# A gather, attention and normalisation kernel: dense steps among the packing passes, two more scatter buffers, and the softmax tables loaded by SP

### Which function is being tuned?

```python
# Z = x is (100000, 256); U is (4, 256, 16); Dmat is (256, 256); dst is sorted
ZU = jnp.einsum('nd,kdr->knr', Z, U)
zs = ZU[:, src, :]
zd = ZU[:, dst, :]
logits = (zs * zd).sum(-1) / scale
seg_max = jax.vmap(lambda l: jax.ops.segment_max(l, dst, num_segments=N))(logits)
exp_l = jnp.exp(logits - seg_max[:, dst])
seg_sum = jax.vmap(lambda e: jax.ops.segment_sum(e, dst, num_segments=N))(exp_l)
alpha = exp_l / (seg_sum[:, dst] + 1e-16)
weighted = alpha[..., None] * zs
agg = jax.vmap(lambda w_: jax.ops.segment_sum(w_, dst, num_segments=N))(weighted)
w = jax.nn.softmax(head_w)
ssa = jnp.einsum('k,knr,kdr->nd', w, agg, U)
Z_half = (1.0 - C) * Z + C * ssa
DZ = Z_half @ Dmat.T
residual = Z_half - DZ @ Dmat
grad_step = Z_half + ETA * (residual @ Dmat)
y = jax.nn.relu(grad_step - ETA * LAM)
out = _layernorm(x + y, axis=-1)
```

### What was edited?

Three dense steps stand after each of the first nine packing passes and six after each of the last two, where one stood after every second pass. A slot of x is taken again four steps after its block's store is issued, and no longer two. The store counts that are still open at the end are raised ahead of the last block's normalisation, but for the last two. The tables are loaded by SP and no longer by ACT, and those of a group's first chunk two places sooner. The score tiles xsT become the first two places of one tile xeT, whose other ten are xdT; once the scores are done they serve as the fourth and fifth stage of the scatter. The score matmuls take both ends of the edges in one instruction, 512 columns wide. In the prologue U and head_w are loaded by ACT, the second product of D moves ahead of U's transposes, and the load of src is waited for separately.

The diff, cut to its core; STAGES gives each brought-back chunk its stage, its number there, and the chunk before it. The lines left out make xeT and its views and the semaphores.

```diff
@@ -78,7 +78,7 @@
                 if t == BT - 1:
                     order.append(("S", b))
-                    free_at.append((done["step"] + 2, places[b][0]))
+                    free_at.append((done["step"] + 4, places[b][0]))
                     stored_at.append(done["step"])
...
@@ -110,8 +110,7 @@
     for k in range(11):
         order.append(("K", k))
-        if k % 2:
-            d()
+        d(3 if k < 9 else 6)
     for k in range(7):
...
@@ -155,7 +154,7 @@
             mid = [[("M", g, 1), ("M", g, 2)], [],
                    [("M", g, 3), ("M", g, 4)], [], [("M", g, 5), ("M", g, 6)], [], [("M", g, 7)], [("M", g, 8)],
-                   [("M", g, 9), ("M", g, 10)], [], [("M", g, 11), ("M", g, 12)], [("M", g, 13)], [], [("T", g * GC)]]
+                   [("M", g, 9), ("M", g, 10)], [], [("M", g, 11), ("M", g, 12)], [("M", g, 13), ("T", g * GC)]]
         dense(); after(); q(7); q(8); q(9)
...
@@ -166,18 +165,38 @@
     normalise(2 * BT)
     order.append(("D", NBLOCKS, 0))
+    for k in range(done["raised"], NBLOCKS - 2):
+        order.append(("G", k))
     order.append(("V", NBLOCKS - 1))
     order.append(("W", NBLOCKS - 1))
     tiles.extend((NBLOCKS - 1, t) for t in range(BT))
     for _ in range(BT // 2):
         normalise(1)
         normalise(1, "dve")
-    for k in range(done["raised"], NBLOCKS):
+    for k in range(NBLOCKS - 2, NBLOCKS):
         order.append(("G", k))
     return order, places
 ORDER, PLACES = schedule()
+
+
+def stages():
+
+
+    places, free, last = [], deque(range(XSB)), {}
+    for j in range(CHUNKS - RING):
+        if j == XSB + 2:
+            free.extendleft((XSB + 1, XSB))
+        s = free.popleft()
+        earlier, number = last.get(s, (None, 0))
+        places.append((s, number, earlier))
+        last[s] = (j, number + 1)
+        free.append(s)
+    return places
+
+
+STAGES = stages()
...
@@ -449,12 +477,7 @@
             sp.wait_ge(tail_set, 1)
             sp.dma_start(dst_i[0:Q - 1, EQ:EQ + 1], dst.rearrange("(q c) -> q c", q=Q)[1:Q, 0:1], allow_slow_non_contiguous=True).then_inc(i_in, 16)
-            sp.dma_start(hw[:, :], head_w.rearrange("(a k) -> a k", a=1).to_broadcast([P, K])).then_inc(h_in, 16)
-            for h in range(HALVES):
-                sp.dma_start(U_sb[:, h, :].rearrange("p (k r) -> p k r", k=K),
-                             U[:, h * P:(h + 1) * P, :].rearrange("k p r -> p k r")).then_inc(u_in, 16)
-            sp.dma_start(src_i[:Q, :], src.rearrange("(q c) -> q c", q=Q)).then_inc(i_in, 16)
-            sp.wait_ge(i_in, I_IN)
+            sp.dma_start(src_i[:Q, :], src.rearrange("(q c) -> q c", q=Q)).then_inc(s_in, 16)
...
@@ -474,6 +497,16 @@
                 sp.wait_ge(out_done[s], 16 * (number + 1))
                 sp.sem_inc(dense_done, 1)
+
+            def load_tables(i):
+                par = i % 2
+                sp.wait_ge(tab_out, TAB_OUT[i // GC])
+                free(sp, agg_done, i - 1)
+                for a, rows in ((1, BC[par][:, 0, :]), (0, Ac[par][:, :]), (2, BC[par][:, 1, :])):
+                    for w in range(2):
+                        cols = slice(i * CHUNK + w * HC, i * CHUNK + (w + 1) * HC)
+                        sp.dma_start(rows[w * F:(w + 1) * F, :], tab[a, :, cols].unsqueeze(1).to_broadcast([K, R, HC])
+                                     ).then_inc(tab_in[par], 16)
...
@@ -529,6 +562,8 @@
                                 sp.dma_start(tab[a, k, g * GS:SLOTS].rearrange("(t n) -> t n", n=P),
                                              ABC[k * GT:k * GT + LAST_GT, a, :]).then_inc(tab_out, 16)
+                elif it[0] == "T":
+                    load_tables(it[1])
                 elif it[0] == "P" and it[2] == 13:
...
@@ -582,24 +617,31 @@
                         ).then_inc(xd_in[r], 16)
+            def stage(s):
+                return XS[:, s, :, :] if s < XSB else xeT[:, s - XSB, :, :].rearrange("p h (a d) -> p (h a) d", d=D)
+
+            def bring(j):
+                s, number, earlier = STAGES[j]
+                pool.wait_ge(spill_out[j % RING], 16 * (j // RING + 1))
+                if earlier is not None:
+                    pool.wait_ge(scat_out[s], 64 * number)
+                elif s >= XSB:
+                    pool.wait_ge(z_ps, CHUNKS)
+                pool.dma_start(stage(s).rearrange("p t d -> p (t d)") if s < XSB else xeT[:, s - XSB, :, :].rearrange("p h n -> p (h n)"),
+                               outc[j, :, :]).then_inc(back_in[s], 16)
+
             pool.wait_ge(t_ps, T["E", CHUNKS - 1, 3] + 1)
             pool.wait_ge(idx_sb, 6)
             pool.wait_ge(need_step, 3)
             for i in range(CHUNKS):
-                s = i % XSB
-
-                def bring(j):
-                    v = j % XSB
-                    pool.wait_ge(spill_out[j % RING], 16 * (j // RING + 1))
-                    free(pool, scat_out[v], 64 * (j // XSB))
-                    pool.dma_start(XS[:, v, :, :].rearrange("p t d -> p (t d)"), outc[j, :, :]).then_inc(back_in[v], 16)
                 if i == 0:
                     bring(0)
                     bring(1)
                 if i + 2 < KEEP:
                     bring(i + 2)
                 if i < KEEP:
-                    pool.wait_ge(back_in[s], 16 * (i // XSB + 1))
+                    s, number, _ = STAGES[i]
+                    pool.wait_ge(back_in[s], 16 * (number + 1))
                 else:
...
@@ -607,13 +649,13 @@
                 for u in range(CT):
                     t = i * CT + u
-                    rows = XS[:, s, u, :] if i < KEEP else XD[:, i % RING, u, :]
+                    rows = stage(s)[:, u, :] if i < KEEP else XD[:, i % RING, u, :]
                     pool.indirect_dma_start(
                         out=out[:, :], out_offset=bass.IndirectOffsetOnAxis(ap=out_idx[:, t:t + 1], axis=0),
                         in_=rows, in_offset=None, bounds_check=N - 1, oob_is_err=False,
                         ).then_inc(scat_out[s] if i < KEEP else scat_last, 16)
-            for s in range(XSB):
-                pool.wait_ge(scat_out[s], 64 * len(range(s, KEEP, XSB)))
+            for s in range(XSB + 2):
+                pool.wait_ge(scat_out[s], 64 * sum(1 for j in range(KEEP) if STAGES[j][0] == s))
             pool.wait_ge(scat_last, 64 * RING)
...
@@ -624,18 +666,19 @@
                                    start=b == 0, stop=b == HALVES - 1)
                 mm.then_inc(w_pe, 1)
+            pe.wait_ge(w_act, 2)
+            for a in range(HALVES):
+                for b in range(HALVES):
+                    mm = pe.matmul(ps[4 + a][:, 0:D], DtD[:, b, a * P:(a + 1) * P], D_sb[:, b, :],
+                                   start=b == 0, stop=b == HALVES - 1)
+                mm.then_inc(w_pe, 1)
             pe.wait_ge(u_in, 16 * HALVES)
             pe.wait_ge(const_step, CONSTS)
             for h in range(HALVES):
                 tr = pe.transpose(ps[6][:F, h * P:(h + 1) * P], U_sb[:, h, :], ident[:, :])
             tr.then_inc(w_pe, 1)
+            pe.wait_ge(w_dve, 15)
             pe.wait_ge(w_act, 4)
-            for a in range(HALVES):
-                for b in range(HALVES):
-                    mm = pe.matmul(ps[4 + a][:, 0:D], DtD[:, b, a * P:(a + 1) * P], D_sb[:, b, :],
-                                   start=b == 0, stop=b == HALVES - 1)
-                mm.then_inc(w_pe, 1)
-            pe.wait_ge(w_dve, 15)
             for h in range(HALVES):
...
@@ -686,13 +729,10 @@
                     pe.wait_ge(t_sb, T["E", i, 3] + 1)
                     free(pe, lg_sb, i)
-                    for s in range(2):
+                    for w in range(2):
                         for h in range(HALVES):
-                            for w in range(2):
-                                cols = slice(w * HC, (w + 1) * HC)
-                                mm = pe.matmul(ps[Z_BANK][w * F:(w + 1) * F, s * HC:(s + 1) * HC], U_sb[:, h, :],
-                                               xdT[:, r, h, cols] if s else xsT[i % 2][:, h, cols],
-                                               start=h == 0, stop=h == HALVES - 1)
+                            mm = pe.matmul(ps[Z_BANK][w * F:(w + 1) * F, :], U_sb[:, h, :],
+                                           xsdT(i)[:, :, h, w * HC:(w + 1) * HC], start=h == 0, stop=h == HALVES - 1)
                     mm.then_inc(z_ps, 1)
...
@@ -789,12 +829,16 @@
         @block.scalar
         def _(act):
-            act.wait_ge(w_dve, 2)
-            act.activation(hw[:, :], hw[:, :], ACT.Exp, bias=hwm[:, :], accum_out=hws[:, :]).then_inc(w_act, 1)
+            act.dma_start(hw[:, :], head_w.rearrange("(a k) -> a k", a=1).to_broadcast([P, K])).then_inc(h_in, 16)
+            for h in range(HALVES):
+                act.dma_start(U_sb[:, h, :].rearrange("p (k r) -> p k r", k=K),
+                              U[:, h * P:(h + 1) * P, :].rearrange("k p r -> p k r")).then_inc(u_in, 16)
             for a in range(HALVES):
                 act.wait_ge(w_pe, 1 + a)
```

(47 more changed lines are left out.)

### Where does the old version spend its time?

How to read it: one execution, slowest core, us unless ns; L and a number is a source line. 1 busy time by engine, 2 the same in 40 slices (tenths; PEclk the granted TensorE clock), 3 DMA queues, 4 the chain that set the end, 5 groups by cost and what they waited for, 6 DMA issues and landing times.

```text
span 1489.5 us, 25053 instructions
## 1 busy us (share of the span) xinstructions
PE 1363.8 (92%) x8036; PEld 1144.5 (77%) x8036; DVE 1046.1 (70%) x3446; ACT 915.9 (61%) x1867; POOL 637.6 (43%) x667
## 2 busy tenths in 40 slices
PE   6499989999999998998999999998779999999991
PEld 4388878778787787887877878787567888888880
DVE  6575567777877677676786777868667777777771
ACT  1067665756667566666665666656356777777771
POOL 5447632434344343443444444414433343334476
PEclk9699999999999999999999999999899999999995
DMA  4058655667576575666657657567677889889896
GB/s 177 1 199 278 235 204 176 217 210 236 199 235 221 189 236 185 226 224 213 227 181 255 222 173 248 193 219 249 246 273 280 275 306 305 274 282 301 301 350 222
DMA packets 93678, 344.18 MB, mean 231 GB/s; under 512 B 16876, under 2 KB 39491, under 8 KB 68503
## 3 DMA queue, kind: packets, MB, share of 16 engines
q1 hardware_dynamic: 39714, 228.76, 43.9%
q0 software_dynamic: 33840, 94.54, 19.7%
q10 hardware_dynamic: 19992, 19.27, 3.9%
HBM read 195.69 MB, written 149.84 MB: 232 GB/s over the span
## 4 chain that ended last, share of the span: by engine, by line
PE 74%; DVE 10%; DMA 4%; ACTq 3%; issue 3%; ACT 3%; POOL 2%; SPq 1%; POOLq 0%; DVEq 0%
PE bank L668 39%; PE bank L658 10%; PE bank L711 8%; PE bank L693 5%; PE bank L684 5%; ACTq L873 3%; PE bank L718 3%; PE bank L701 2%; DMA tab<-ABC 2%; POOL out L611 2%; DVE part_sum L1149 1%; DVE stats L1030 1%; DMA BC<-tab 1%; PE bank L756 1%; DVE xs L1025 1%
## 5 line engine op out<-in xcount | busy, mean ns | idle before, releaser
L668 PE MATMUL bank<-Md,xT 128*128 128x256 f32 x3136 | 757.8, 385 | 33.0 <-ACT xT L807 29.8
L668 PEld LDWEIGHTS bank<-Md,xT 128*128 128x128 f32 x3136 | 574.6, 193 | 100.5 <-ACT xT L807 33.1
L807 ACT ACTIVATE xT<-bank 128x512 f32<-128x512 f32 x392 | 232.1, 592 | 282.4 <-PE bank L658 175.9
L820 ACT ACTIVATE xs<-xs,nmr,rstd 128x256 f32<-128x256 f32 x624 | 360.1, 593 | 34.8 <-DVE nmr L1049 34.7
L580 POOL DMA_INDIRECT XD<-in_x,dst_idx x196 | 186.3, 951 | 433.9 <-DMA outc<-XD 386.0
L1025 DVE SCALAR_TENSOR_TENSOR xs<-bank,xs 128x512 f32<-128x512 f32 x312 | 215.4, 690 | 206.2 <-PE bank L668 205.7
L573 POOL DMA_INDIRECT XS<-in_x,src_idx x196 | 196.0, 1000 | 112.2 <-issue 56.1
L1030 DVE BATCH_NORM_STATS2 stats<-xs 128x6 f32<-128x256 f32 x624 | 224.6, 402 | 0.0
L658 PE MATMUL bank<-ident,xs 128*128 128x128 f32 x1248 | 192.5, 278 | 0.8 <-DVE Md L942 0.5
L611 POOL DMA_INDIRECT out<-XS,out_idx x156 | 155.6, 998 | 83.0 <-issue 77.4
L711 PE MATMUL bank<-Mh,xdT 128*128 128x256 f32 x784 | 185.5, 381 | 0.0
(11 more groups left out here) (175 smaller groups left out, 1348.8 us busy)
## 6 DMA issues: line engine op xcount, KB each, us to landing
xs<-in_x SPq DMA_DIRECT2D x78, 1024.0 KB, 7.9
out<-xs SPq DMA_DIRECT2D x78, 1024.0 KB, 4.6
xdT<-in_x SPq DMA_DIRECT2D x20, 1024.0 KB, 6.6
outc<-XD SPq DMA_DIRECT2D x39, 512.0 KB, 6.9
XS<-outc POOLq DMA_DIRECT2D x39, 512.0 KB, 7.7
out<-xdT SPq DMA_DIRECT2D x19, 1024.0 KB, 9.4
BC<-tab ACTq DMA_DIRECT2D x196, 64.0 KB
Ac<-tab ACTq DMA_DIRECT2D x98, 64.0 KB
```

The source lines that it names most:

```text
L668: mm = pe.matmul(ps[Y_BANK[y % NY]][:, u * D:(u + 1) * D], xT[n % XT][:, u, h, :], Md[:, h, :], start=h == 0, stop=h == HALVES - 1)
L807: act.activation(xT[n % XT][:, :, :, :].rearrange("p u h n -> p (u h n)"), ps[T_BANK[t % NT]][:, :], ACT.Copy).then_inc(t_sb, 1)
L820: act.activation(v, v, ACT.Identity, bias=nmr[par][:, t:t + 1], scale=rstd[par][:, t:t + 1]).then_inc(normed, 1)
```

### What were the times without the change?

| what | before |
|---|---|
| median of 3 runs | 1497.36 us |
| lowest and highest | 1491.49 and 1503.63 us |
| the profiled execution, its own time | 1491.26 us |
| span of the profiled execution | 1489.5 us |
| PE busy | 1363.8 us, 92% of the span |
| DVE busy | 1046.1 us, 70% |
| ACT busy | 915.9 us, 61% |
| POOL busy | 637.6 us, 43% |
| moved by DMA | 344.18 MB, mean 231 GB/s |

### What was predicted before the run?

PE was taken to bound the kernel up to about 1457 us and POOL's scatter the rest; 1497 less 27 (packing), 18 (tables), 3 (prologue) and 8 (tail) gave 1441 us, 8 in 10 between 1415 and 1472 us.

### Did it help?

Faster: a run takes 3.7% less time than it did.

The changed kernel took 1438.28 us (median of 4 runs, 1434.36 to 1443.11); the kernel before took 1500.49 us (median of 4 runs, the three of the table above and one more). The ratio is 0.9627, with a 95% interval of 0.9575 to 0.968: faster by 3.7%. The forecast was 1441 us. The profiled execution took 1434.36 us, with a span of 1432.6 us.

What follows compares the result with a forecast made beforehand.

Steps and rivals of the forecast that it cites:

- Dense steps fill PE's gap in the packing: In packing, PE works 2.70 of 30 us; dense steps fill the idle time, worth about 27 us at the full clock.
- SP waits for the tables and no longer ACT: In the edge loop, PE waits 29.8 us for ACT's copies; with SP waiting instead, 15 to 20 us come back.
- The shorter prologue: At the kernel's start, the shorter prologue gives 2 to 3 us.
- The scatter must keep up with two more stages: POOL's scatter starts 40 to 60 us later; two stages remove most of 171.8 us waiting; end 25 us behind PE, not 33.
- The other side of the forecast: Transfers set the scatter's pace, stages only queue more; 50 us later start ends at about 1545 us; slower over 1%: 0.09.

### Why was the prediction right, and what its terms really were?

The time was forecast at 1441 us and measured at 1438.28 us. The main cause of the gain is that PE, which bounds the kernel, ends 46.6 us earlier (1409.7 instead of 1456.3 us; 1411 us was forecast), with a tail that is 10.3 us shorter. Two moves made PE end earlier: the tables went from ACT to SP (with them put back on ACT, at their old places in the order, the kernel took 1467.74 us, 29.5 us more) and dense steps went among the packing passes (with the old order there it took 1455.41 us, 17.1 us more). The two added scatter stages let the time follow PE: with three stages instead of five the same kernel took 1528.26 us, 90 us more, and would have been 2.5% slower than before.

| what | span us | PE's end | tail behind it |
|---|---|---|---|
| before | 1489.5 | 1456.3 | 33.2 |
| the change | 1432.6 | 1409.7 | 22.9 |
| the change, three scatter stages | 1524.9 | 1394.9 | 130.0 |
| the change, tables on ACT | 1461.0 | 1438.1 | 22.9 |
| the change, old packing order | 1452.0 | 1429.0 | 23.0 |
| before, with the two more stages alone | 1477.2 | 1453.3 | 23.9 |

**Dense steps fill PE's gap in the packing, forecast at 27 us: right in kind, too large.** The one idle time of 24.1 us went, but 17.1 us of time came back. Between 24 and 174 us PE is still idle for 9.0 us, of which 6.9 us are waits for ACT's copies. DVE makes the packing passes and the residuals of the dense steps too: from 24 to 60 us it is busy for 35.36 of 36 us, and with the old order it was busy for 35.45 us. The forecast filled PE's gap as if DVE had room beside its passes. The 34 steps that went ahead are some 74 us of PE's work (2.17 us each in the last stretch of the changed kernel), but PE's placing matmuls came 54 us later for them (116.7 instead of 62.8 us). By this estimate 20 us are left, and PE's end moved by 19.3 us.

**SP waits for the tables and no longer ACT, forecast at 15 to 20 us: right in kind, too small.** The trace's waits were read rightly: with the tables on ACT PE waited 28.9 us for the copies, with SP 8.8 us. What was left out is that PE also ran slower: with the same instructions it was busy for 8.3 us longer, at a mean granted clock of 0.975 against 0.981. The 20.1 and 8.3 us make up the 28.4 us by which PE's end moved. The Trainium skill, page "DMA: Bandwidth & Descriptors", section "Issuing engines are not separate DMA queues", says that issuing transfers from several engines only saves the sequencer's time, which it calls usually small relative to the transfer. The trace does not agree with "usually small" for this case: moving the table loads to another engine, those of a group's first chunk also two places sooner, was worth 29.5 us, as ACT's stand holds up the copies that PE needs.

**The shorter prologue, forecast at 2 to 3 us of gain: wrong in sign.** The first dense step began 3.9 us later than before (23.77 against 19.83 us). The change frees SP to load five blocks of x of 1 MB each at 2.8 us, ahead of the landing of U's 64 KB, which the weights need first. The transposes of U moved from 9.63 to 16.00 us, and behind PE's wait of 4.4 us for U the granted clock was 0.50, the lower level of 1.2 GHz, up to the first dense step. With the loads of x held until U had landed, the transposes began at 10.99 us, the clock there was 1.00, the first dense step began at 16.91 us, and the kernel took 1433.2 us. So the forecast gain, 2.9 us against the 19.83 us of before, lay in the change but for the order of these loads.

**The scatter must keep up with two more stages: right, and the forecast rests on it.** The scatter began 36 us later (forecast 40 to 60), went at 6.4 instead of 10.9 us a chunk, and caught up with the dense blocks, so that the tail shrank by 10.3 us (forecast 8). The other side of the forecast, that the transfers set the scatter's pace and queue up, at 1545 us, did not come: the transfers still had room. From 1180 to 1310 us they ran at 389 GB/s with a share of 1.00, where the kernel before ran at 296 GB/s and 0.88 from 1200 to 1440 us, and PE was busy for all of those 130 us. What that side described is near what three stages gave (1528.26 us): without more stages a later scatter means a later end.

**What the forecast left out.** The faster scatter costs PE something: with three stages PE ended 14.8 us earlier than with five. The scatter, the dense blocks and the table loads meet in the last rounds of the loop, the table loads arrive late, and PE waits 22.5 us there for the running sums instead of 8.9 us. The two stages alone in the kernel before raised that wait from 13.0 to 19.0 us.

That the sum came within 3 us is in part luck, since the errors nearly cancel: packing 10 us less than forecast, the tables 11.5 us more, the prologue some 7 us worse than forecast (3.9 us lost, 2 to 3 us expected), the tail 2 us better. The forecast's own terms put PE's end at 1409 us (1457 less 27, 18 and 3), where it says 1411 us. By PE's end the packing gives 19.3 us, the tables 28.4 us and the prologue takes 3.9 us, 43.8 us of the 46.6. The rest is not settled. The added cost of the faster scatter would have to be paid for by more gains that were not isolated, such as the later reuse of the slots. But two profiled executions whose code is the same up to the scatter (before, alone and with the stages) began it at 1005.0 and 994.5 us, so single spans do not settle terms of this size.

### What carries over to other kernels?

A bound engine that is made to end earlier gains nothing if a side chain paces the end: here the chain that had 33 us of tail would have had 130 us, and two more buffers, taken from tiles that were dead by then, were worth 90 us only together with the rest (0.6% alone). Before filling a gap of one engine, sum the work of the engine that makes the gap; it may be just as full. Loads that are needed first should be in front of the large ones, and a compute engine on the path should not be the one that stands waiting to issue transfers.

### What did the runs show of the hardware that was not expected?

- One issue of a 64 KB table load on SP took up to 8.22 us (median 0.83 us) in the changed kernel, whose transfers ran at 308 GB/s where its loads stuck longest (1041 to 1165 us); on ACT before the change the longest was 1.66 us, in a kernel that moved 252 GB/s in its last rounds (1005 to 1133 us), and with five stages and the tables on ACT it was 4.45 us, at 299 GB/s (1049 to 1190 us). While an issue is stuck, what stands behind it in the engine's list waits: behind two issues of 7.44 us at 1104.32 us, SP's next load was issued at 1111.80 us.
- The slice of 35.8 us with the most traffic moved 420 GB/s. The Trainium skill, page "DMA: Bandwidth & Descriptors", section "Specifications", gives 435 GB/s as the ceiling of the fabric; the trace agrees in that it stays below, with 389 GB/s held over 130 us at a DMA share of 1.00.
- Eight f32 matmul instructions of 512 columns and 64 output partitions took as long as sixteen of 256 columns, 1.87 and 1.88 us.
- After PE had stood for 4.4 us for U its granted clock was 0.50 (1.2 GHz) from 16.00 to 23.70 us, and two groups of four matmuls took 4.15 us; where U came in time the clock was 1.00 (2.4 GHz) from 11.00 to 16.90 us, and the same eight took 2.26 us.
